# The state space of a decoder kernel: five of eight input products scaled on ScalarE and turned by TensorE, two products moved to GpSimd, and the experts' constants on another queue

## The chip, the cores and the metric

The kernel runs on one core of a Trainium2 chip. TensorE multiplies matrices and writes PSUM, VectorE (DVE), ScalarE (ACT) and GpSimd (POOL) work element by element on 128 partitions, SyncE (SP) issues transfers. GpSimd does not touch PSUM in this kernel. The metric is the device time of one launch in microseconds, lower is better.

## The reference

Two decoder layers on 4 sequences of 512 tokens of width 512, each with three parts (a state space, a latent attention and a mixture of experts; then a linear attention, a causal attention and routed heads). The change touches the first and the third part:

```python
# state space: B=4, L=512, I=1024 channels, N=16 states
dt = softplus(ts @ dt_proj_w.T + dt_proj_b)          # [b, l, i]
dA  = exp(dt[..., None] * A)                         # decay, [b, l, i, n]
dBx = (dt * u)[..., None] * Bm[:, :, None, :]        # input, [b, l, i, n]
h[t] = dA[t] * h[t-1] + dBx[t]                       # along l
y = einsum('blin,bln->bli', h, Cm) + D * u
y = y * silu(gate)
x = layernorm(x + y @ out_proj_w.T)
# experts: the 2 best of 8 for each token
scores = x @ Wg.T
topk_s, topk_i = top_k(scores, 2)                    # shares: softmax(topk_s)
y = sum over the chosen e of share * ((silu(x @ W1[e].T) * (x @ W2[e].T)) @ W3[e].T)
x = layernorm(x + y)
```

## The kernel before

`program` runs six stages one after the other; `state_space` is the first and `experts` the third. Each engine has a program of its own, in the order written out by hand, and semaphores say what is done.

**State space.** It takes the 4 sequences (`b`) one after the other. For each, TensorE projects x, VectorE does the causal convolution, ScalarE the nonlinear functions, VectorE finishes the softplus that gives `dt`; `u`, `gate` and `dt` then lie in SBUF with 128 channels on the partitions and 512 positions along the row, in 8 blocks of channels (`blk`). Then comes the loop: for each block eight *duos* (`j`), a duo being two of the 16 states, so 64 duos for a sequence (`g` counts them through all sequences, `n` counts the blocks). A duo goes through these steps:

- ScalarE makes the two decays, `exp(a * dt)`, 512 elements each (L381), into a ring of three.
- The input dt*u*B is made in one of two ways. For duos 0 and 4 (`OWN`) VectorE multiplies `dtu` with rows of B that a transfer has broadcast to all partitions (`own_inputs`, L445) and leaves it in SBUF. For the other six (`DIAG`) TensorE does it: `dtu` of the block has been turned by four transposes into `dtuT` with positions on the partitions (`turn`, L245; copied out by ScalarE, L371), and a product of `dtuT` with a diagonal matrix of B turns it back and scales it in one go (`inputs`, L258), four products of 256 columns with the two states interleaved, into PSUM. GpSimd builds the diagonal matrices ahead of the loop of each sequence (L410).
- VectorE scans: `h = decay * h + input`, twice (L461).
- GpSimd multiplies h with C (`product`, L398) into `hc`; for duo 3 (`MINE`) VectorE does. h and hc have two buffers each.
- TensorE adds both states of `hc` into the block's y in PSUM by a product with the identity (`sums`, L268).

Per block VectorE also makes `dtu` of the next block (`dt_u`, L435) and, some duos into the next block, takes y over (`finish`: u*D + y, L466, then times `gate`, L469). TensorE's order is: the input of the duo two ahead, then the sums of the duo before. At the end of a sequence come the output projection and the layernorm. An fp32 product runs in two passes, so the trace has two records for each; a transpose has one.

**Experts.** SyncE issues, on one queue, the identity, the four loads of x (1 MB each), ten small tables, two clears, all weights of the eight experts and then four copies of x to `acc`. TensorE starts when all eleven constants are there (`CONSTS`), turns x, computes the router's logits; VectorE makes the tables that say which token goes to which tile; GpSimd gathers the rows of each tile by indirect transfers from `x_src`, and TensorE runs the tiles. GpSimd starts its first gather when the table is ready and the four copies to `acc` are done (`copied`); later it adds each tile's result to `acc`, also by indirect transfers.

Of the kernel before, what the change touches and what calls it, by code (L numbers as in the profile page):

```python
# [10 lines left out]
ALU = mybir.AluOpType  # L11
# [3 lines left out]
P = 128  # L15
BANK = 512
# [52 lines left out]
OWN = (0, 4)  # L69
DIAG = tuple(j for j in range(DUOS) if j not in OWN)  # L70
MINE = (3,)


def state_space(nc, xT, x_rows, w_in, w_x, w_dt, w_out, conv_w, conv_b, dt_b, a_log, d_skip,
                ident, bc_dram, x_out):

# [3 lines left out]
    with ExitStack() as ctx:  # L80
# [17 lines left out]
        c_all, b_own = s.sb("c_all", [P, NSTATE, SEQ]), s.sb("b_own", [P, 2 * len(OWN), SEQ])  # L98
# [12 lines left out]
        decay, dbx_own = [work[:, 2 * i:2 * i + 2, :] for i in range(3)], work[:, 6:8, :]  # L111
        h, hc = ([w_in_sb[:, k, INNER:].rearrange("p (a n) -> p a n", a=2) for k in ks] for ks in ((0, 1), (2, 3)))
        res = diag[:, :, :, :, :].rearrange("p a j n i -> p (a j n i)")[:, 0:TB * D].rearrange("p (t n) -> p t n", t=TB)

        proj = s.ps("proj", [P, 2, BANK])
        dbx_ps = s.ps("dbx", [P, 2, TB, P, 2])
# [4 lines left out]
        bc_stored, stored, own_in = s.sem("bc_stored"), s.sem("stored"), s.sem("own_in")  # L121
# [7 lines left out]
        decay_ready, dbx_ready, own_ready = s.sem("decay_ready"), s.sem("dbx_ready"), s.sem("own_ready")  # L129
        h_ready, hc_pool, hc_dve, hc_summed = s.sem("h_ready"), s.sem("hc_pool"), s.sem("hc_dve"), s.sem("hc_summed")  # L130
# [30 lines left out]
        on_pe = [g for g in range(ALL) if g % DUOS in DIAG]  # L161
        rank_pe = {g: i for i, g in enumerate(on_pe)}
        mine = [g for g in range(ALL) if g % DUOS in MINE]
        others = [g for g in range(ALL) if g % DUOS not in MINE]
        rank_hc = {g: (hc_dve if group is mine else hc_pool, i + 1) for group in (mine, others) for i, g in enumerate(group)}

        def multiplied(eng, g):

            sem, n = rank_hc[g]
            eng.wait_ge(sem, n)  # L170
# [4 lines left out]
        def _(sp):  # L175
# [10 lines left out]
            for b in range(BATCH):  # L186
# [6 lines left out]

                for i, j in enumerate(OWN):
                    rows(b_own[:, 2 * i:2 * i + 2, :], 2 * j, 2, own_in)
# [10 lines left out]
                sp.wait_ge(dbx_ready, len(DIAG) * NBLK * (b + 1))  # L206
# [9 lines left out]
        def _(pe):  # L216
# [31 lines left out]
            def inputs(g):  # L248
                b, blk, j, n = parts(g)
                i = rank_pe[g]  # L250
                if i >= 2:
                    pe.wait_ge(h_ready, 2 * on_pe[i - 2] + 2)
                if j == DIAG[0]:
                    pe.wait_ge(turned, n + 1)
                    if blk == 0:
                        pe.wait_ge(diag_ready, TB * (b + 1))
# [2149 lines left out]
```

## Time and profile before

| | us |
|---|---|
| median of 3 runs | 4853.52 (4852.94 to 4857.38) |
| the profiled execution | 4850.11 |
| its span, first to last instruction | 4848.3 |
| mean granted TensorE clock | 0.952 of full speed |

| engine | busy us | share of the span |
|---|---|---|
| TensorE (PE) | 4257.0 | 88% |
| VectorE (DVE) | 2656.0 | 55% |
| ScalarE (ACT) | 1559.5 | 32% |
| GpSimd (POOL) | 1305.4 | 27% |

The state space takes about the first 1430 us of the span, and the experts those from about 3348 to 3794. The shares are means over six stages that have different limits, so what a change in one stage does has to be read from that stage. PEld is TensorE's loading of weights, which overlaps its products. In a row of groups, the shape after the names is partitions x elements, "mean ns" is that of one instruction, and after the last bar stands the idle time of the engine just ahead of the group, with what ended most of it. In a timeline, the first number is the start and the second the length of a run of `xN` like instructions, both in us.

### The profile page before, as it was taken

How to read it: one execution, taken by the hardware profiler on the slowest of the kernel's cores; microseconds unless marked ns; L12 is line 12 of the kernel's file. 1: busy time of each engine (PE TensorE's matmuls, PEld its weight loads, DVE VectorE, ACT ScalarE, POOL GpSimd, SP SyncE). 2: the span in 40 equal slices, each digit the busy share in tenths (PEclk: the TensorE clock that was granted, in tenths of full speed). 3: DMA queues.
4: the chain of work that ended last, by engine and by line, in shares of the span. 5: the costliest groups of instructions: out<-in, count | busy, mean ns of one | idle time of the engine just before them, and what ended most of it. 6: DMA issues, size and time to landing. Idle time of an engine off the chain costs nothing. (4 is left out here: it accounts for less than half of the span.)

```text
span 4848.3 us, 41200 instructions
## 1 busy us (share of the span) xinstructions
PE 4257.0 (88%) x14871; PEld 2134.0 (44%) x14871; DVE 2656.0 (55%) x3542; ACT 1559.5 (32%) x2863; POOL 1305.4 (27%) x674
## 2 busy tenths in 40 slices
PE   7888888898878999999999999995899697999455
PEld 3543544544543444444444444443565343444222
DVE  6977977977953444444454445443100344666655
ACT  4325325325323333333333333332122110555311
POOL 2642642633532222232223222220232010000000
PEclk9999999999999999999999999998899898999777
DMA  3001001001012111111111111103433301000200
GB/s 124 0 26 61 1 26 62 0 35 44 1 50 80 43 43 38 35 62 32 32 32 54 32 36 35 44 25 145 131 66 59 150 18 73 1 20 18 116 35 17
DMA packets 58610, 230.53 MB, mean 48 GB/s; under 512 B 8304, under 2 KB 10096, under 8 KB 46128
## 3 DMA queue, kind: packets, MB, share of 16 engines
q1 hardware_dynamic: 49680, 207.49, 11.9%
q0 software_dynamic: 8736, 20.45, 2.3%
q8 instruction: 122, 2.00, 0.2%
q14 instruction: 72, 0.59, 0.0%
HBM read 183.35 MB, written 44.56 MB: 47 GB/s over the span
## 5 line engine op out<-in xcount | busy, mean ns | idle before, releaser
L921 POOL TENSOR_TENSOR lat_prob<-lat_prob,lat_inv 128x1024 f32<-128x1024 f32 x256 | 479.5, 1894 | 1343.9 <-DVE lat_inv L957 1343.9
L398 POOL TENSOR_TENSOR ssm_w_in<-ssm_w_in,ssm_c_all 128x1024 f32<-128x1024 f32 x224 | 557.4, 2495 | 456.0 <-PE ssm_y L268 243.6
L268 PE MATMUL ssm_y<-ssm_w_in,ssm_id 128*128 128x512 f32 x1024 | 482.5, 598 | 11.7 <-DVE ssm_w_in L398 7.0
L258 PE MATMUL ssm_dbx<-ssm_diag,ssm_dtuT 128*128 128x256 f32 x1536 | 374.2, 387 | 112.5 <-DVE ssm_w_in L461 109.5
L461 DVE TENSOR_TENSOR_SCAN ssm_w_in<-ssm_work,ssm_dbx 128x512 f32<-128x512 f32 x384 | 442.7, 1201 | 49.4 <-ACT ssm_work L381 36.6
L770 PE MATMUL lat_proj<-lat_probT,lat_kv 128*128 128x512 f32 x1024 | 453.0, 595 | 0.0
L963 DVE COPY lat_probT<-lat_turned 128x512 f32<-128x512 f32 x256 | 176.8, 690 | 465.0 <-PE lat_turned L806 465.0
L860 ACT ACTIVATE lat_prob<-lat_score,lat_nmax 128x1024 f32<-128x1024 f32 x256 | 285.4, 1115 | 447.9 <-DVE lat_nmax L952 447.7
L381 ACT ACTIVATE ssm_work<-ssm_dt,ssm_a 128x512 f32<-128x512 f32 x512 | 331.2, 713 | 264.8 <-DVE ssm_w_in L461 264.7
L258 PEld LDWEIGHTS ssm_dbx<-ssm_diag,ssm_dtuT 128*128 128x128 f32 x1536 | 288.8, 191 | 253.1 <-DVE ssm_w_in L461 174.5
L952 DVE TENSOR_REDUCE lat_nmax<-lat_score 128x1 f32<-128x1024 f32 x256 | 301.4, 1219 | 136.2 <-PE lat_score L794 136.2
L806 PEld LDWEIGHTS lat_turned<-lat_id,lat_prob 128*128 128x128 f32 x2048 | 238.2, 142 | 168.9 <-issue 87.8
L770 PEld LDWEIGHTS lat_proj<-lat_probT,lat_kv 128*128 128x128 f32 x1024 | 189.5, 190 | 238.3 <-issue 238.3
L806 PE MATMUL lat_turned<-lat_id,lat_prob 128*128 128x128 f32 x2048 | 271.1, 276 | 22.2 <-POOL lat_prob L921 22.2
L268 PEld LDWEIGHTS ssm_y<-ssm_w_in,ssm_id 128*128 128x128 f32 x1024 | 192.6, 191 | 177.1 <-issue 137.8
L794 PE MATMUL lat_score<-lat_kr,lat_qr 64*128 64x512 f32 x1024 | 255.0, 616 | 0.7 <-ACT lat_qr L853 0.7
L227 PE MATMUL ssm_proj<-ssm_xT,ssm_w_in 128*128 128x512 f32 x512 | 227.2, 601 | 25.9 <-DMA ssm_id<-in_ident 12.4
L781 PE MATMUL lat_proj<-lat_fold_o,lat_mean 128*128 128x512 f32 x512 | 241.8, 596 | 0.7 <-ACT lat_mean L853 0.7
L738 PE MATMUL lat_proj<-lat_xT,lat_w_query 128*128 128x512 f32 x512 | 238.2, 608 | 0.0
L867 ACT COPY lat_probT<-lat_turned 128x512 f32<-128x512 f32 x256 | 150.4, 587 | 270.8 <-PE lat_turned L806 270.8
L744 PE MATMUL lat_proj<-lat_qh,lat_w_wide 128*128 128x512 f32 x384 | 198.0, 611 | 26.4 <-DVE lat_terms L943 25.5
L461 DVE TENSOR_TENSOR_SCAN ssm_w_in<-ssm_work 128x512 f32<-128x512 f32 x128 | 209.1, 1674 | 15.3 <-ACT ssm_work L381 5.2
(307 smaller groups left out, 5746.0 us busy)
## 6 DMA issues: line engine op xcount, KB each, us to landing
lat_w_query<-in_lat_query SPq DMA_DIRECT2D x32, 512.0 KB, 3.2
lat_w_rank<-in_lat_rank SPq DMA_DIRECT2D x32, 448.0 KB, 3.2
ssm_c_all<-bc_rows SPq DMA_DIRECT2D x12, 1024.0 KB, 9.9
lat_w_wide<-in_lat_wide SPq DMA_DIRECT2D x32, 384.0 KB, 3.0
lat_fold_o<-folds SPq DMA_DIRECT2D x24, 512.0 KB, 3.6
moe_up_w<-in_moe_up SPq DMA_DIRECT2D x8, 1408.0 KB, 19.6
ssm_w_in<-in_ssm_in SPq DMA_DIRECT2D x5, 2048.0 KB, 9.1
rou_route<-in_route SPq DMA_DIRECT2D x8, 1024.0 KB, 15.1
```

The costliest lines, as they stand in the source:

```text
L258: mm = pe.matmul(dbx_ps[:, i % 2, t, :, :].rearrange("p n a -> p (n a)"), dtuT[:, n % 2, t, :], diag[:, t, DIAG.index(j), :, :].rearrange( ...
L268: mm = pe.matmul(y_ps[:, n % 2, :], id_sb[:, :], hc[g % 2][:, i, :], start=(j == 0 and i == 0), stop=(j == DUOS - 1 and i == 1))
L381: act.activation(decay[g % 3][:, i, :], dt[:, blk, :], ACT.Exp, scale=a_sb[:, c:c + 1]).then_inc(decay_ready, 1)
L398: return eng.tensor_tensor(hc[g % 2], h[g % 2], c_all[:, 2 * j:2 * j + 2, :], ALU.mult)
L461: dve.tensor_tensor_scan(h[g % 2][:, i, :], decay[g % 3][:, i, :], sources[i], 0.0, ALU.mult, ALU.add).then_inc(h_ready, 1)
L770: mm = pe.matmul(out, kv[:, b % 2, k, :], probT[:, h, k, :], start=(k == 0), stop=(k == KT - 1))
L781: mm = pe.matmul(out, mean[:, h, t * P:(t + 1) * P], fold_o[:, u % 2, h, :], start=(h == 0), stop=(h == 1))
L794: mm = pe.matmul(score[:, h, half, :], qr[r:r + ROPE, u % 2, q * P:(q + 1) * P], kr[r:r + ROPE, u % 2, half * BANK:(half + 1) * BANK], sta ...
L806: mm = pe.transpose(turned[:, half, k * P:(k + 1) * P], prob[:, q % 2, h, (4 * half + k) * P:(4 * half + k + 1) * P], id_sb[:, :])
L860: act.activation(prob[:, q % 2, h, :], score[:, h, :, :].rearrange("p a n -> p (a n)"), ACT.Exp, bias=nmax[:, q, h:h + 1], accum_out=total ...
L921: pool.tensor_tensor(prob[:, q % 2, h, :], prob[:, q % 2, h, :], inv[:, q, h:h + 1].broadcast_to([P, CTX]), ALU.mult).then_inc(scaled, 1)
L952: dve.tensor_reduce(nmax[:, q, h:h + 1], score[:, h, :, :].rearrange("p a n -> p (a n)"), AX_X, ALU.max, negate=True).then_inc(max_done, 1)
```

## The change

In the state space, no duo's input is built by VectorE any more. Duos 1, 3 and 5 (`DIAG`) keep the diagonal product. For duos 0, 2, 4, 6 and 7 (`TURN`) ScalarE multiplies the turned `dtuT` with the two columns of B, eight multiplications of 128x128 by a per-partition factor (`scale`), into a ring of two buffers `scaled_sb`, and TensorE turns the result back by eight transposes into PSUM, the two states each in a bank of its own. All eight duos go through TensorE's `inputs`. The product with C is GpSimd's for all duos. h, hc and the decays have rings of three. GpSimd also makes `dtu` of the next block, behind duo 0, and the product with `gate` (`closed`), behind duo 3 of the next block. TensorE turns `dtu` of the next block at duo 3, and ScalarE copies it out behind the decays of duo 6. The loads of B rows are gone, and the diagonal matrices are half as many.

In the experts, ten constants are issued by ScalarE on its own queue; TensorE starts with three of them (`gates_in`: identity, `regroup`, `w_gate`) and waits for the other eight (`consts_in`) only ahead of the counting. GpSimd waits for the copies to `acc` behind its first five gathers instead of ahead of them.

The diff, cut to its core:

```diff
-OWN = (0, 4)
-DIAG = tuple(j for j in range(DUOS) if j not in OWN)
-MINE = (3,)
+DIAG = (1, 3, 5)
+TURN = tuple(j for j in range(DUOS) if j not in DIAG)
+RING = 3
...
-        decay, dbx_own = [work[:, 2 * i:2 * i + 2, :] for i in range(3)], work[:, 6:8, :]
+        decay = [work[:, 2 * i:2 * i + 2, :] for i in range(RING)]
...
-        dbx_ps = s.ps("dbx", [P, 2, TB, P, 2])
+        dbx_ps = s.ps("dbx", [P, 2, 2 * BANK])
...
             def inputs(g):
                 b, blk, j, n = parts(g)
-                i = rank_pe[g]
-                if i >= 2:
-                    pe.wait_ge(h_ready, 2 * on_pe[i - 2] + 2)
...
+                if g >= 2:
+                    pe.wait_ge(h_ready, 2 * (g - 2) + 2)
+                if j in DIAG:
                     pe.wait_ge(turned, n + 1)
...
+                    pe.wait_ge(diag_ready, TB * (b + 1))
+                    for t in range(TB):
+                        mm = pe.matmul(dbx_ps[:, g % 2, 2 * t * P:2 * (t + 1) * P], dtuT[:, n % 2, t, :],
+                                       diag[:, t, DIAG.index(j), :, :].rearrange("p n a -> p (n a)"), start=True, stop=True)
+                else:
+                    r = rank[g]
+                    for i in range(2):
+                        pe.wait_ge(scaled, 2 * r + i + 1)
+                        for t in range(TB):
+                            mm = pe.transpose(dbx_ps[:, g % 2, i * BANK + t * P:i * BANK + (t + 1) * P], scaled_sb[:, r % 2, i, t, :],
+                                              id_sb[:, :])
                 mm.then_inc(dbx_ready, 1)
...
-                    if j == 4 and blk + 1 < NBLK:
+                    if j == 3 and blk + 1 < NBLK:
                         turn(NBLK * b + blk + 1)
...
+                def scale(g):
+                    if g % DUOS not in TURN:
+                        return
+                    j, n = parts(g)[2:]
+                    r = rank[g]
+                    act.wait_ge(turned, n + 1)
+                    if r >= 2:
+                        act.wait_ge(dbx_ready, turning[r - 2] + 1)
+                    for i in range(2):
+                        for t in range(TB):
+                            ins = act.mul(scaled_sb[:, r % 2, i, t, :], dtuT[:, n % 2, t, :], bT[:, t, 2 * j + i:2 * j + i + 1])
+                        ins.then_inc(scaled, 1)
+
                 turned_out(NBLK * b)
+                start, end = NBLK * DUOS * b, NBLK * DUOS * (b + 1)
+                scale(start)
                 act.wait_ge(dt_ready, NBLK // 2 * (b + 1))
...
+                    if g + 1 < end:
+                        scale(g + 1)
+                    if j == 6 and blk + 1 < NBLK:
                         if n >= 1:
-                            act.wait_ge(dbx_ready, len(DIAG) * n)
+                            act.wait_ge(dbx_ready, DUOS * n)
                         turned_out(n + 1)
...
+            def closed(n):
+                blk = n % NBLK
+                pool.wait_ge(y_taken, n + 1)
+                pool.tensor_tensor(gate[:, blk, :], u[:, blk, :], gate[:, blk, :], ALU.mult).then_inc(y_done, 1)
...
+                for g in range(NBLK * DUOS * b, NBLK * DUOS * (b + 1)):
+                    blk, j, n = parts(g)[1:]
+                    pool.wait_ge(h_ready, 2 * g + 2)
+                    if g >= RING:
+                        pool.wait_ge(hc_summed, g - RING + 1)
...
+                    pool.tensor_tensor(hc[g % RING], h[g % RING], c_all[:, 2 * j:2 * j + 2, :], ALU.mult).then_inc(hc_ready, 1)
+                    if j == 0 and blk + 1 < NBLK:
+                        if n >= 1:
+                            pool.wait_ge(proj_full, at((n - 1) // NBLK, "turn", (n - 1) % NBLK) + 1)
+                        pool.tensor_tensor(dtu[:, (n + 1) % 2, :], dt[:, blk + 1, :], u[:, blk + 1, :], ALU.mult).then_inc(dtu_ready, 1)
+                    if j == 3 and blk:
+                        closed(n - 1)
+                closed(NBLK * b + NBLK - 1)
...
-                for i, j in enumerate(OWN):
-                    rows(b_own[:, 2 * i:2 * i + 2, :], 2 * j, 2, own_in)
...
@@ experts @@
-CONSTS = 11
+CONSTS = 8
...
-            for dst, src in ((iota_sb, iota), (gate_sb, w_gate), (segment_sb, segment), (full_sb, full_tiles)):
-                sp.dma_start(dst[:, :, :], src).then_inc(consts_in, 16)
-            for dst, src in ((row_sb, row_id), (before_sb, before), (spare_sb, spare_id), (lane_sb, lane), (step_sb, step_of),
-                             (regroup_sb, regroup)):
-                sp.dma_start(dst[:, :], src).then_inc(consts_in, 16)
...
-            pe.wait_ge(consts_in, CONSTS * 16)
+            pe.wait_ge(gates_in, 3 * 16)
...
             pe.wait_ge(both_ready, 1)
+            pe.wait_ge(consts_in, CONSTS * 16)
...
+            act.dma_start(regroup_sb[:, :], regroup).then_inc(gates_in, 16)
+            act.dma_start(gate_sb[:, :, :], w_gate).then_inc(gates_in, 16)
+            for dst, src in ((iota_sb, iota), (segment_sb, segment), (full_sb, full_tiles)):
+                act.dma_start(dst[:, :, :], src).then_inc(consts_in, 16)
+            for dst, src in ((row_sb, row_id), (before_sb, before), (spare_sb, spare_id), (lane_sb, lane), (step_sb, step_of)):
+                act.dma_start(dst[:, :], src).then_inc(consts_in, 16)
...
             pool.wait_ge(spare_in, 2 * 16)
-            pool.wait_ge(copied, 4 * 16)
...
             for j in range(XG):
                 gather(j)
+            pool.wait_ge(copied, 4 * 16)
```

## Rows read from the trace of the kernel before

**Rows 1.** By stage: stretch, length, busy PE, PEld, DVE, ACT, POOL; PEclk; DMA share; GB/s.
```profile
131.10:305.70 174.60, 153.25 (x511) 93.56 (x510) 162.13 (x134) 64.98 (x102) 107.40 (x43) 1.00 0.00 1
...
3350.00:3420.00 70.00, 33.21 (x196) 27.68 (x196) 21.82 (x92) 12.63 (x22) 0.00 (x0) 0.60 1.02 377
```

**Rows 2.** The page's costliest groups: line, engine, operation | busy, mean ns | idle.
```profile
L398 POOL TENSOR_TENSOR ssm_w_in<-ssm_w_in,ssm_c_all 128x1024 f32<-128x1024 f32 x224 | 557.4, 2495 | 456.0 <-PE ssm_y L268 243.6
...
L461 DVE TENSOR_TENSOR_SCAN ssm_w_in<-ssm_work,ssm_dbx 128x512 f32<-128x512 f32 x384 | 442.7, 1201 | 49.4 <-ACT ssm_work L381 36.6
...
L381 ACT ACTIVATE ssm_work<-ssm_dt,ssm_a 128x512 f32<-128x512 f32 x512 | 331.2, 713 | 264.8 <-DVE ssm_w_in L461 264.7
...
L461 DVE TENSOR_TENSOR_SCAN ssm_w_in<-ssm_work 128x512 f32<-128x512 f32 x128 | 209.1, 1674 | 15.3 <-ACT ssm_work L381 5.2
```

**Rows 3.** Groups by line and shape, first 1500 us: input built by VectorE, diagonal matrices.
```profile
L445 DVE TENSOR_TENSOR ssm_work<-ssm_dtu,ssm_b_own 128x1024 f32<-128x1024 f32 x64 | 118.9, 1857 | 0.1
...
L410 POOL TENSOR_TENSOR ssm_diag<-ssm_id,ssm_bT 128x768 f32<-128x768 f32 x32 | 66.9, 2124 | 321.9 <-ACT ssm_bT L359 321.9
```

**Rows 4.** GpSimd: two products in a row (timeline, start and length); 512 elements (groups).
```profile
332.26 4.65 POOL L398 TENSOR_TENSOR ssm_w_in<-ssm_w_in,ssm_c_all 128x1024 f32<-128x1024 f32 x2 [1.48 <-PE ssm_y L268]
...
L1579 POOL TENSOR_TENSOR lin_q_pos<-lin_qT,lin_row 128x512 f32<-128x512 f32 x16 | 20.3, 1266 | 246.8 <-ACT lin_qT L1558 246.8
```

**Rows 5.** What TensorE waited for from 131 to 306: us, times, longest.
```profile
PE ssm_dbx L258 <- DVE ssm_w_in L461: 20.0, 12, 1.8
```

**Rows 6.** Timeline of TensorE in one block, and of transposes in the next stage.
```profile
146.58 1.88 PE L268 MATMUL ssm_y<-ssm_w_in,ssm_id 128*128 128x512 f32 x4
...
148.30 1.89 PE L258 MATMUL ssm_dbx<-ssm_diag,ssm_dtuT 128*128 128x256 f32 x8
...
1721.55 1.04 PE L806 MATMUL lat_turned<-lat_id,lat_prob 128*128 128x128 f32 x8
...
1722.42 1.88 PE L770 MATMUL lat_proj<-lat_probT,lat_kv 128*128 128x512 f32 x4
```

**Rows 7.** Timeline of VectorE: first scans and end of the first sequence's loop.
```profile
106.39 2.34 DVE L461 TENSOR_TENSOR_SCAN ssm_w_in<-ssm_work 128x512 f32<-128x512 f32 x2 [1.30 <-ACT ssm_work L381]
...
330.82 2.33 DVE L461 TENSOR_TENSOR_SCAN ssm_w_in<-ssm_work,ssm_dbx 128x512 f32<-128x512 f32 x2 [0.21 <-POOL ssm_w_in L398]
...
338.98 0.75 DVE L466 SCALAR_TENSOR_TENSOR ssm_u<-ssm_u,ssm_d,ssm_y 128x512 f32<-128x512 f32 x1 [5.84 <-PE ssm_y L268]
...
339.77 0.69 DVE L469 TENSOR_TENSOR ssm_gate<-ssm_u,ssm_gate 128x512 f32<-128x512 f32 x1
```

**Rows 8.** ScalarE: timeline ahead of the first scans; operations with per-partition operand.
```profile
103.18 0.60 ACT L366 ACTIVATE ssm_gate<-ssm_proj 128x512 f32<-128x512 f32 x1 [2.46 <-PE ssm_proj L227]
...
105.56 5.01 ACT L381 ACTIVATE ssm_work<-ssm_dt,ssm_a 128x512 f32<-128x512 f32 x8
...
L1900 ACT ACTIVATE cau_prob<-cau_score,cau_nmax 128x512 f32<-128x512 f32 x64 | 43.6, 690 | 5.7 <-DVE cau_nmax L1963 5.2
...
L1900 ACT ACTIVATE cau_prob<-cau_score,cau_nmax 128x128 f32<-128x128 f32 x64 | 23.1, 370 | 3.3 <-DVE cau_nmax L1963 3.2
```

**Rows 9.** Experts' opening: timeline, and the issues and landings of x and its copies.
```profile
3363.47 5.55 PE L1127 MATMUL moe_out<-moe_id,moe_x 128*128 128x128 f32 x24 [25.73 <-DMA moe_regroup<-in_moe_regroup]
...
L1092 SPq DMA_DIRECT2D moe_x<-rows x4: 424/430/737, 3348.6 to 3350.0; - x4
...
DMA to landing us min/median/max: 5.1/14.8/20.4
...
3391.28 5.48 SPq L1105 DMA_DIRECT2D moe_down_w<-in_moe_down  x1
...
3411.26 0.17 DVE L1359 CAST moe_table<-moe_table_f 128x39 int32<-128x39 f32 x1
...
3423.59 1.26 POOL L1275 DMA_INDIRECT moe_ring<-rows,moe_table  x1 [111.35 <-DMA acc<-moe_x]
...
3427.45 1.08 PE L1172 MATMUL moe_turn<-moe_id,moe_ring 128*128 128x128 f32 x4 [16.58 <-DMA moe_ring<-rows,moe_table]
```

More of the change, by code:

```diff
@@ L159, in parts @@
             return g // (NBLK * DUOS), g // DUOS % NBLK, g % DUOS, g // DUOS
[L161 to L170, printed above, removed]
+        turning = [g for g in range(ALL) if g % DUOS in TURN]
+        rank = {g: i for i, g in enumerate(turning)}
         block = ctx.enter_context(nc.Block())
@@ L265, in sums @@
                     pe.wait_ge(y_taken, n - 1)
[L266 removed]
+                pe.wait_ge(hc_ready, g + 1)
                 for i in range(2):
[L268 removed]
+                    mm = pe.matmul(y_ps[:, n % 2, :], id_sb[:, :], hc[g % RING][:, i, :], start=(j == 0 and i == 0),
                                    stop=(j == DUOS - 1 and i == 1))
@@ L297, in _ @@
                 start = NBLK * DUOS * b
-                mine_pe = [g for g in on_pe if g // (NBLK * DUOS) == b]
-                inputs(mine_pe[0])
-                inputs(mine_pe[1])
+                inputs(start)
+                inputs(start + 1)
                 for g in range(start, start + NBLK * DUOS):
                     blk, j = parts(g)[1:3]
-                    if j == 4 and blk + 1 < NBLK:
+                    if j == 3 and blk + 1 < NBLK:
                         turn(NBLK * b + blk + 1)
-                    if g in mine_pe and mine_pe.index(g) + 2 < len(mine_pe):
-                        inputs(mine_pe[mine_pe.index(g) + 2])
+                    if g + 2 < start + NBLK * DUOS:
+                        inputs(g + 2)
                     if g > start:
@@ L506, in _ @@
                 start = NBLK * DUOS * b
-                own_inputs(start)
                 for g in range(start, start + NBLK * DUOS):
@@ L510, in _ @@
                     scan(g)
-                    if g + 1 < start + NBLK * DUOS and (j + 1) % DUOS in OWN:
-                        own_inputs(g + 1)
-                    if j == 1 and blk + 1 < NBLK:
-                        dt_u(n + 1)
                     if j == 2 and blk:
                         finish(n - 1)
-                    if j - 1 in MINE:
-                        product(dve, g - 1).then_inc(hc_dve, 1)
                 finish(NBLK * b + NBLK - 1)
```

88 lines of the change are left out of this document (26 added, 62 removed).

## The prediction, made before the change was run

> **What bounds the kernel now.** I read the table by stages first. In six whole blocks of the first sequence's state loop (131.1 to 305.7, 29.1 us a block) VectorE is busy 162 of 174.6 us, TensorE 153, GpSimd 107, ScalarE 65, with TensorE at full clock (1.00, so 2.4 GHz) and no DMA traffic to speak of [rows 1]. So VectorE is nearly full, and the reader should ask what fills it. In the costliest groups a scan costs 1.20 us when its addend lies in PSUM and 1.67 us when it lies in SBUF, on the same 512 elements; the duos whose input VectorE builds itself are those of 1.67, and building them costs 1.86 us for 1024 elements [rows 2, 3]. GpSimd's product is 2.50 us in the mean, but two in a row, with VectorE in PSUM scans, take 4.65, so 2.33 each [rows 2, 4]: engines that both work from SBUF hold each other up. The waits say the rest: TensorE stands still 20.0 us in these six blocks, 3.3 a block, for scans that VectorE has not finished [rows 5]. The loop is bound by VectorE, with TensorE close behind; the other engines have room.
>
> **TensorE after the change.** From the starts of one block: the four records (two products of 512 columns, two passes each) that add a duo into y take 146.58 to 148.30, 1.72 us, where the last record's own end is 0.16 later; the eight records that make a duo's input by a diagonal take 1.89 with that end, so 1.73; eight transposes of 128x128 in the next stage take 1721.55 to 1722.42, 0.87 [rows 6]. Before, a block is 8 x 1.72 + 6 x 1.73 + 0.44 (four transposes of dt*u) = 24.6. After, three diagonal duos and five turned ones: 8 x 1.72 + 3 x 1.73 + 5 x 0.87 + 0.44 = 23.7. Bounds for a transposed duo: 0.87 back to back, 1.04 if the end of the last record is waited for [rows 6]; I take 0.87, as two duos' groups adjoin work that doesn't depend on them.
>
> **VectorE.** Removed from a block: two builds (2 x 1.86), dt*u, the product of duo 3, the gate product, and the longer SBUF scans. Left are 16 scans and one fused take-over of y (0.75 [rows 7]). One scan from PSUM takes 1.20 and two in a row 2.33 [rows 2, 7], so 1.13 from start to start and 2.26 a duo: 8 x 2.26 + 0.75 = 18.8 us. That a scan reads a contiguous bank instead of every second element I price at nothing: the row of 1.67 is for SBUF, the PSUM row 1.20 is the nearer; a gain there would be hidden by TensorE.
>
> **GpSimd.** Eight products at 2.33 and two new operations of 512 elements at 1.27 each [rows 4]: 21.2 us a block. Its new wait for the take-over of y stands ahead of the product of duo 4; TensorE and later the scan three duos on wait for that product, but there is slack: in TensorE's order the sums of duo g come behind the input of duo g+3, which waits for scan g+1 (2.26 after scan g) and takes 0.87 or 1.73, while product g takes 2.33 from scan g on. So it is at least 0.8 us early, and what the two operations of 1.27 put in its way is given back by a pace of 2.6 to 3.5 us a duo against 2.33. At the last block of a sequence the gate product is 1.27 instead of 0.69 in the open.
>
> **ScalarE.** Sixteen decays, eight of which take 5.01 us with 0.71 for the last, so 0.614 from start to start; the copy of turned dt*u (512 elements, taken as a decay, 0.6); and 40 new scalings of 128 elements by a per-partition factor, which the trace doesn't have [rows 8]. With a per-partition operand 512 elements cost 0.690 and 128 elements 0.370, so 0.83 ns an element [rows 8]. A decay of 0.713 [rows 2] shortened by 384 elements is 0.713 - 0.320 = 0.393 long and starts 0.614 - 0.320 = 0.294 after the last. These are the bounds, 0.294 if scalings overlap as decays do and 0.393 if not; I take 0.294 since both are the same form from SBUF to SBUF. Then a block costs 9.8 + 0.6 + 40 x 0.294 = 22.2, at 0.393 it costs 26.1. Its new waits (dt*u turned; the buffer of two turned duos before) have been met by then, since two turned duos lie between; queued behind them are the next decays, for which VectorE waits.
>
> **Sum of the state space.** TensorE, 23.7, is the longest, so it sets the block; nothing in the loop asks it to stand still: the input of duo g+2 waits for scan g, which with 2.26 of VectorE in 2.6 to 3.5 of TensorE a duo is done in time. From the first scan to the last: eight blocks of 23.7 = 189.6, less what lies outside (the first turn, two inputs, the last three sums, 8.2), plus the wait for the first two scans (3.7) and the last scan (2.4): 187.5. It was 106.39 to 333.15 = 226.8. Tail to the end of the last gate product: 2.33 + 1.9 + 0.75 + 1.27 and 0.15 of hand-offs = 6.4, it was 7.3 (333.15 to 340.46) [rows 7]. Ahead of it, the first duo's eight scalings (2.35 us) now stand between the copy that follows the last gate (103.18) and the first decay (105.56) [rows 8], uncovered. A sequence gains 226.8 + 7.3 - 187.5 - 6.4 - 2.35 = 37.8, four gain 151. The diagonal matrices go from 32 to 16 instructions of 2.1 us, ahead of the loop [rows 3]; they hold up VectorE's softplus there, but TensorE's last gate projection, for which ScalarE waits 2.46 [rows 8], is what comes last ahead of the decays. I count 0, at most 1 us a sequence. The two broadcasts of B rows dropped from SP's queue (512 KB each, by their shapes) count 0: the loop shows a DMA share of 0.00 and no wait for them [rows 1].
>
> **The experts' opening.** TensorE's first transposes begin at 3363.47, released by the last of ten constants behind the x loads on one queue; the x loads are issued from 3348.6 on and the quickest takes 5.1 us to land, so 3353.7 for the first [rows 9]. With three constants wanted instead of eleven, two of them first on their queue, the opening starts some 9.5 us earlier, and with it the table (ready 3411.5, then 3402). The gathers then wait only for the table, not until 3423.59 for the copies [rows 9]. Next in line are the weights: the last issue at 3391.28 plus 20.4, the longest landing of the transfers around it, is 3412, and the early gathers add some 2 us. TensorE's first gathered tile moves from 3427.45 to about 3414: gain 13. Bounds: 0 if something else holds the gathers, 18 if nothing does after the gather's 4 us. The first scatter now waits behind five gathers for the copies, at about 3426; it has its data some 20 us after the first tile, so that wait is covered.
>
> In the 70 us from 3350 the DMA engines are full (share 1.02 [rows 1]), so nothing there lands sooner for being issued elsewhere; only order and waits can gain. The Trainium skill's page "Trainium Kernel Development and Optimization", section Key Constraints, says the same of queues: those of SP, ACT and POOL share 16 DMA engines, and issuing from several saves issue time alone. By that rule taken alone this edit would give nothing and the time would be about 4702.
>
> **Total.** 4850.1 (span 4848.3) - 151 - 13 = 4686 against the profiled execution, which is 3.4 below the median of the runs shown; against the median, 4853.5 - 164 = **4689**.
>
> **Rivals.**
> 1. *ScalarE binds.* The scalings don't overlap: 0.393 each, a block of 26.1, 2.4 more than forecast; 32 blocks, +77: 4766. For it: a shorter operation leaves less to overlap. Against it: the 0.1 by which decays overlap doesn't look like a share of their length. The Trainium skill ("ScalarE: Activation LUTs", section Rules for kernel authors) budgets about 0.3 us per ACTIVATE with a pointer operand and 0.83 ns per element; that is 0.406 for a scaling, and by an estimate from it a block would be near 28.5 and the time near 4820. The trace's slope agrees, but its decays come every 0.614, where that budget has 0.725.
> 2. *The hand-off remains.* TensorE still stands 3.3 us a block for scans, as now [rows 5], since inputs still wait for the scan two duos back: 27.0 a block, +106: 4795. Against it: that wait came from VectorE being full, which it won't be.
> 3. *Slower: the small scaling is dear.* One mechanism: each of the 40 operations costs over (29.1 - 10.4) / 40 = 0.47 us, because of its per-partition factor or its waits. At 0.6 a block is 34.4, 5.3 over now, +170 less the experts' 13: about 5010. No row of one ScalarE operation on 128 elements is that long (0.370).
> 4. *The experts' edit does nothing*, since full DMA engines hold gathers and weights as long as before: 4702.
>
> **Numbers.** About 10 us (0.2%) is what a measurement can tell here. Forecast 0.58, rival 4 0.09, rival 1 0.13, rival 2 0.12, rival 3 0.05; 0.03 for within 0.2%, if the costs of rivals 1 and 2 add up near the old block. So faster 0.92, same 0.03, slower 0.05. The forecast and rivals 4 and 1 hold 0.80: 4670 (the upper bounds of the experts' part and of the opening's softplus) to 4770.
>
> **What would show it.** In the changed profile: blocks of 23.7 us; TensorE without a wait for scans or scalings in the loop; scans of 1.20 all alike; GpSimd products at 2.33; scalings some 0.29 apart; the first scan of a sequence 2.4 later against the last gate; the first transposes of the experts at about 3354 less what the state space gained, the first gathered tile about 13 us earlier against the stage's start. I am wrong if scalings come 0.36 apart or more (then ScalarE's 24.8 sets the block), if TensorE waits for products, or if gathers crawl among the weights.

## The result and the profile after

The changed kernel takes 4690.28 us, the median of 4 runs (4688.52 to 4697.52), where the kernel before took 4853.66 on the same chip (4852.94 to 4857.38): a ratio of 0.9665, 95% interval 0.9648 to 0.9681. The profiled execution is 4688.69, its span 4686.9. The forecast was 4689.

The length of each stage, from the first transfer that it issues to the first of the next, says where the time went. These are the rows of the changed kernel that carry it (first and last start us), and the table beside the same rows of before:

```profile
L649 SPq DMA_DIRECT2D lat_id<-in_ident x1: 336/336/336, 1292.5 to 1292.5; - x1
L1083 SPq DMA_DIRECT2D moe_id<-in_ident x1: 338/338/338, 3200.2 to 3200.2; - x1
L1439 SPq DMA_DIRECT2D lin_id<-in_ident x1: 333/333/333, 3637.0 to 3637.0; - x1
L1747 SPq DMA_DIRECT2D cau_id<-in_ident x1: 333/333/333, 3940.6 to 3940.6; - x1
L2073 SPq DMA_DIRECT2D rou_id<-in_ident x1: 333/333/333, 4390.8 to 4390.8; - x1
```

| stage | before | after | difference |
|---|---|---|---|
| state space (ssm) | 1442.5 | 1292.5 | -150.0 |
| latent attention (lat) | 1905.7 | 1907.7 | +2.0 |
| experts (moe) | 446.2 | 436.8 | -9.4 |
| linear attention (lin) | 302.1 | 303.6 | +1.5 |
| causal attention (cau) | 456.2 | 450.2 | -6.0 |
| last stage (rou) | 295.6 | 296.1 | +0.5 |

Two stages were edited, and they hold 159.4 of 161.4 us. The others drift: over all kernels run here the causal attention, whose code no kernel changes, takes 450.2 to 457.3. Its 6 us can be put down to no edit.

**The loop.** Seven blocks of the first sequence's state loop, and 70 us of the experts' opening, in the columns of [rows 1]:

```profile
119.80:285.90 166.10, 166.10 (x701) 106.21 (x700) 135.06 (x120) 157.89 (x407) 146.73 (x69) 1.00 0.00 1
3202.00:3272.00 70.00, 33.77 (x200) 28.13 (x200) 21.51 (x92) 13.08 (x23) 5.33 (x5) 0.60 1.02 363
```

TensorE was busy 153 of 174.6 us; now it is busy all the time, and the list of its waits in this stretch, which named 20.0 us for scans [rows 5], is empty. VectorE has gone from 93% to 81%, ScalarE from 37% to 95%, GpSimd from 62% to 88%. The costliest groups, as [rows 2, 3] had them:

```profile
L463 DVE TENSOR_TENSOR_SCAN ssm_w_in<-ssm_work,ssm_dbx 128x512 f32<-128x512 f32 x342 | 398.4, 1208 | 110.5 <-issue 85.2
L427 POOL TENSOR_TENSOR ssm_w_in<-ssm_w_in,ssm_c_all 128x1024 f32<-128x1024 f32 x171 | 404.5, 2366 | 156.0 <-DVE ssm_w_in L463 154.0
L380 ACT ACTIVATE ssm_scaled<-ssm_dtuT,ssm_bT 128x128 f32<-128x128 f32 x1280 | 389.9, 389 | 24.6 <-PE ssm_dbx L256 24.5
L408 POOL TENSOR_TENSOR ssm_gate<-ssm_u,ssm_gate 128x512 f32<-128x512 f32 x32 | 40.7, 1271 | 11.6 <-DVE ssm_u L468 11.6
L431 POOL TENSOR_TENSOR ssm_dtu<-ssm_dt,ssm_u 128x512 f32<-128x512 f32 x28 | 35.9, 1281 | 0.0
L417 POOL TENSOR_TENSOR ssm_diag<-ssm_id,ssm_bT 128x768 f32<-128x768 f32 x16 | 34.4, 2181 | 312.5 <-ACT ssm_bT L356 312.5
```

All scans are now of the short kind, and GpSimd's product has gone from 2.50 us in the mean to 2.37. In the timeline of TensorE, a turned duo starts its neighbour 0.87 us later and a diagonal one 1.73, as [rows 6] had it:

```profile
143.59 0.60 PE L238 MATMUL ssm_proj<-ssm_id,ssm_dtu 128*128 128x128 f32 x4
144.02 1.89 PE L249 MATMUL ssm_dbx<-ssm_diag,ssm_dtuT 128*128 128x256 f32 x8
145.75 1.88 PE L266 MATMUL ssm_y<-ssm_w_in,ssm_id 128*128 128x512 f32 x4
147.47 1.04 PE L256 MATMUL ssm_dbx<-ssm_id,ssm_scaled 128*128 128x128 f32 x8
148.34 1.88 PE L266 MATMUL ssm_y<-ssm_more,ssm_id 128*128 128x512 f32 x4
...
167.32 0.60 PE L238 MATMUL ssm_proj<-ssm_id,ssm_dtu 128*128 128x128 f32 x4
```

From turn to turn: 167.32 - 143.59 = 23.73 us a block.

**The ends of a sequence**, against [rows 7, 8], in the timeline of all engines (brackets: idle time just before, and what ended it):

```profile
101.83 0.60 ACT L363 ACTIVATE ssm_gate<-ssm_proj 128x512 f32<-128x512 f32 x1 [2.46 <-PE ssm_proj L220]
102.32 0.58 ACT L368 COPY ssm_dtuT<-ssm_proj 128x512 f32<-128x512 f32 x1
102.94 2.44 ACT L380 ACTIVATE ssm_scaled<-ssm_dtuT,ssm_bT 128x128 f32<-128x128 f32 x8
...
106.69 2.56 ACT L393 ACTIVATE ssm_work<-ssm_dt,ssm_a 128x512 f32<-128x512 f32 x4
107.55 4.55 DVE L463 TENSOR_TENSOR_SCAN ssm_w_in<-ssm_work,ssm_dbx 128x512 f32<-128x512 f32 x4 [6.66 <-ACT ssm_work L393]
...
293.14 2.33 DVE L463 TENSOR_TENSOR_SCAN ssm_w_in<-ssm_work,ssm_dbx 128x512 f32<-128x512 f32 x2 [0.26 <-issue]
...
299.98 0.75 DVE L468 SCALAR_TENSOR_TENSOR ssm_u<-ssm_u,ssm_d,ssm_y 128x512 f32<-128x512 f32 x1 [4.50 <-PE ssm_y L266]
300.80 1.26 POOL L408 TENSOR_TENSOR ssm_gate<-ssm_u,ssm_gate 128x512 f32<-128x512 f32 x1 [2.90 <-DVE ssm_u L468]
302.21 29.40 PE L312 MATMUL ssm_proj<-ssm_w_out,ssm_gate 128*128 128x512 f32 x64 [2.28 <-POOL ssm_gate L408]
```

Eight scalings take 2.44 us. From the first scan's start to the last's end it is 187.9 us, and 6.6 more to the end of the gate product. The last row is new to the argument: the out-projection took 27.70 before and takes 29.40. TensorE's clock is granted at half there (1.2 GHz), behind its idle 2.28 us; before, the idle was 1.66 us and the clock stayed. Slices of 2 us, columns as above:

```profile
302.00:304.00 2.00, 1.79 (x3) 0.82 (x4) 0.00 (x0) 0.00 (x0) 0.07 (x1) 0.72 0.98 395
304.00:306.00 2.00, 2.00 (x4) 0.70 (x3) 0.00 (x0) 0.00 (x0) 0.00 (x0) 0.50 1.02 422
306.00:308.00 2.00, 2.00 (x6) 1.02 (x5) 0.00 (x0) 0.00 (x0) 0.00 (x0) 0.93 0.48 197
```

**The experts**, against [rows 9]. Times against the stage's own start (3348.17 before, 3200.18 after):

```profile
3206.40 5.17 PE L1115 MATMUL moe_out<-moe_id,moe_x 128*128 128x128 f32 x24 [16.64 <-DMA moe_gate<-in_moe_gate]
...
3223.76 0.19 DVE L1301 COPY moe_logit<-moe_up 128x32 f32<-128x32 f32 x1 [22.74 <-DMA moe_step_of<-in_moe_step]
...
3256.29 0.17 DVE L1354 CAST moe_table<-moe_table_f 128x39 int32<-128x39 f32 x1
...
3257.43 1.26 POOL L1269 DMA_INDIRECT moe_ring<-rows,moe_table  x1 [93.14 <-DVEq L1355]
...
3270.29 1.09 PE L1161 MATMUL moe_turn<-moe_id,moe_ring 128*128 128x128 f32 x4 [14.39 <-DMA moe_down_w<-in_moe_down]
```

First transposes +6.2 (it was +15.3), table +56.1 (+63.1), first gather +57.3 (+75.4), first gathered tile +70.1 (+79.3). The tile is now released by the last down weight, not by its gather. VectorE's first copy of logits hardly moved, +23.6 (+23.9): it waits for all eight constants, and the last of them lands at +23.6, where on SP's queue it had landed at +14.6. The last weight lands at +70.0 (+64.7).

### The profile page after: what moved, and what is told of

It is laid out like the page before. It is cut to its first block and busy times, and to the rows that moved or that the text cites. A ratio compares the mean times of both kernels' runs of the same rounds, so it can differ in the third digit from the quotient of the medians.

```text
span 4686.9 us, 43707 instructions
## 1 busy us (share of the span) xinstructions
PE 4213.8 (90%) x15383; PEld 2130.0 (45%) x15383; DVE 2396.9 (51%) x3386; ACT 1921.9 (41%) x4143; POOL 1392.4 (30%) x750
## 5 line engine op out<-in xcount | busy, mean ns | idle before, releaser
L463 DVE TENSOR_TENSOR_SCAN ssm_w_in<-ssm_work,ssm_dbx 128x512 f32<-128x512 f32 x342 | 398.4, 1208 | 110.5 <-issue 85.2
L427 POOL TENSOR_TENSOR ssm_w_in<-ssm_w_in,ssm_c_all 128x1024 f32<-128x1024 f32 x171 | 404.5, 2366 | 156.0 <-DVE ssm_w_in L463 154.0
L380 ACT ACTIVATE ssm_scaled<-ssm_dtuT,ssm_bT 128x128 f32<-128x128 f32 x1280 | 389.9, 389 | 24.6 <-PE ssm_dbx L256 24.5
L266 PE MATMUL ssm_y<-ssm_w_in,ssm_id 128*128 128x512 f32 x684 | 321.1, 593 | 0.0
L463 DVE TENSOR_TENSOR_SCAN ssm_more<-ssm_work,ssm_dbx 128x512 f32<-128x512 f32 x170 | 198.2, 1208 | 53.1 <-issue 43.3
L427 POOL TENSOR_TENSOR ssm_more<-ssm_more,ssm_c_all 128x1024 f32<-128x1024 f32 x85 | 201.0, 2365 | 62.6 <-DVE ssm_more L463 61.6
L256 PEld LDWEIGHTS ssm_dbx<-ssm_id,ssm_scaled 128*128 128x128 f32 x1280 | 151.0, 143 | 103.2 <-issue 86.7
```

Source lines behind the costliest of these rows:

```text
L266: mm = pe.matmul(y_ps[:, n % 2, :], id_sb[:, :], hc[g % RING][:, i, :], start=(j == 0 and i == 0), stop=(j == DUOS - 1 and i == 1))
L380: ins = act.mul(scaled_sb[:, r % 2, i, t, :], dtuT[:, n % 2, t, :], bT[:, t, 2 * j + i:2 * j + i + 1])
L427: pool.tensor_tensor(hc[g % RING], h[g % RING], c_all[:, 2 * j:2 * j + 2, :], ALU.mult).then_inc(hc_ready, 1)
L463: dve.tensor_tensor_scan(h[g % RING][:, i, :], decay[g % RING][:, i, :], source, 0.0, ALU.mult, ALU.add).then_inc(h_ready, 1)
```

## The experiments

Each kernel ran five times (the experts' part alone ten) and has a profile. "Changed" is the kernel of the result; where no other is named, an edit is made to it. Ratios are to the kernel before, measured beside on the same chip; the groups of experiments ran on different chips. Stages and timelines are those of the one profiled execution of each kernel.

### The two halves

The first takes the state-space part of the change alone, the second the experts' part alone (the hunks of the diff).

> The change's state space with the experts of before. My theory from the two traces: the state-space stage shrinks by 150.0 us (1442.5 to 1292.5) whatever the experts do, and the experts' stage stays at 446: some 4700, 9 above the changed kernel. The attention stage behind the experts was 6.0 us shorter after the change without an edit of its own; if that belongs to the state space's part, it shows here as well (456 to 450), if it belongs to the experts' part it does not (4704), and if it shows in neither or at random it is drift between executions. Rival: the two parts hide each other, then this kernel lies near 4690 or well over 4704.

> The experts' edit with the state space of before. My theory: the stage goes from 446.2 to 436.8, first transposes some 9 us earlier, table 7 us earlier, first gathered tile 9 us earlier and released by the down weights: 4853.7 - 9.4 = 4844, or 4838 if the 6 us of the attention stage come from this edit. The prediction's 13 would be 4841 with the first tile 13 us earlier. Rival, full DMA engines let nothing gain: 4854 with the first tile where it was.

State space alone: 4699.84 us, ratio 0.9686 (0.9673 to 0.9700); its stages are 1293.9 and 446.7. Experts alone: 4839.32, ratio 0.9975 (0.9965 to 0.9984); 1442.6 and 437.0, first tile at +69.7. The halves don't touch each other. The causal attention took 450.4 and 452.8, so its 6 us follow neither.

### What sets the block: four and two diagonal duos

```diff
-DIAG = (1, 3, 5)
+DIAG = (1, 3, 5, 7)      # second kernel: (2, 5)
```

> Four duos by diagonals and four turned, instead of three and five. TensorE gets 1.73 - 0.87 = 0.86 us more work a block, ScalarE eight scalings less (2.3 us). Theory that TensorE's own records set the block: 23.73 + 0.86 = 24.6 us, 32 blocks, +27.5: 4718. Rival, that ScalarE, busy 157.89 of 166.10 us, sets the pace through the scalings that TensorE turns: the block falls or stays, 4615 to 4690. Rival, that the scans' hand-off sets it: no change, 4690.

> Two duos by diagonals and six turned. TensorE's records come to 23.73 - 0.86 = 22.9 us a block; ScalarE gets eight scalings more, 2.34 us on a busy 22.6: 24.4 (by the sum of starts, 16 x 0.614 + 48 x 0.292 + 0.55) to 24.9. Theory: the two engines lie within about 1 us of each other, so now ScalarE sets the block, 24.4 to 24.9, 4711 to 4728, and TensorE waits for scalings about 1.5 to 2 us a block. Rival, that ScalarE has room to spare and only TensorE counts: 22.9, 4663.

Both are slower than the changed kernel: 4714.80 (ratio 0.9718, 0.9705 to 0.9731) and 4708.42 (0.9704, 0.9691 to 0.9717). The same stretch in their profiles, four diagonal duos first, then two:

```profile
119.80:285.90 166.10, 166.10 (x676) 107.20 (x675) 130.40 (x115) 138.52 (x338) 142.84 (x68) 1.00 0.00 1
```

```profile
119.80:285.90 166.10, 159.83 (x681) 97.58 (x681) 130.31 (x116) 166.10 (x444) 144.06 (x68) 1.00 0.00 1
```

With four, TensorE stays full and ScalarE falls to 83%; turns of dt*u come every 24.58 us, the expected 24.6. With two, ScalarE is the full engine, TensorE waits 5.5 us for scalings, and turns come every 24.31: a little less than the 24.4 to 24.9 expected, with 0.8 us of waiting a block for 1.5 to 2. TensorE sets the changed block. ScalarE is next: busy 157.89 / 7 = 22.6 of 23.73 us in the changed kernel, and the whole 24.31 with one more turned duo. The kernel with four was expected 3 us slower than it was, and its stage (1311.9) grew by 19.4 us, not 27.5. Its first block is not one that TensorE sets: it takes 17.0 and 17.8 us from the first turn to the second, where the changed kernel's first sequence takes 18.2. And two of its four out-projections kept the clock, 1.7 us each.

### The products on GpSimd

One kernel puts dt*u and every gate product back on VectorE, the other only the last gate product of each sequence; this is the second one's edit.

```diff
+dve.wait_ge(y_taken, NBLK * b + NBLK)
+dve.tensor_tensor(gate[:, NBLK - 1, :], u[:, NBLK - 1, :], gate[:, NBLK - 1, :], ALU.mult).then_inc(y_done, 1)
```

> dt*u and the gate product back on VectorE, everything else as changed. Theory that TensorE alone sets the block: VectorE gets 2 x 0.69 us a block on a busy 19.3 of 23.73, GpSimd loses 2.55, the block stays 23.7; only the end of a sequence gains, where the gate product costs 0.69 instead of 1.27 and TensorE's idle before the out-projection falls from 2.28 to about 1.7 us: 4 x 0.6, with TensorE's clock kept there 4 x 2.3: 4681 to 4688. Rival: the moves to GpSimd matter, because VectorE's order delays a scan behind the take-over of y; then TensorE waits for scans and the kernel is slower than 4690 by 8 or more.

> Only the last gate product of each sequence on VectorE; the loop is untouched. The out-projection starts 0.6 us sooner. Theory that a longer idle of TensorE ahead of it (2.28 us, 1.66 before the change) costs it the full clock for the first microseconds: the clock stays 1.00 after the shorter idle, the out-projection is 27.7 instead of 29.4 us, 4 x 2.3 = 9 us gain: 4681. Rival, that the clock falls for another reason: 4 x 0.6, 4688, with rows of 0.5 still there behind 302 us.

4689.90 (ratio 0.9667, 0.9654 to 0.9680) and 4683.91 (0.9655, 0.9642 to 0.9669), where 4681 to 4688 and 4681 were expected. By the ratio neither can be told from the changed kernel, but all five runs of the second (4684.89 at most) lie below all of the changed kernel (4688.52 at least). The stages are 1286.0 and 1285.1; the five profiles with the changed state space as it is have 1289.6 to 1294.3. By the trace, the way from a sequence's first turn to its out-projection is 200.3 and 200.0 us in the first sequence, 200.6 in the changed kernel: that is about the tail's 0.6. A block takes 23.75 and 23.73, so the loop doesn't care on which engine the two products are. The out-projection keeps its clock in all eight sequences. In the second kernel:

```profile
303.48 27.71 PE L312 MATMUL ssm_proj<-ssm_w_out,ssm_gate 128*128 128x512 f32 x64 [1.66 <-DVE ssm_gate L513]
```

### The first duo by a diagonal

```diff
-DIAG = (1, 3, 5)
+DIAG = (0, 2, 4)
```

> Diagonal duos 0, 2, 4 instead of 1, 3, 5: the same work in the block, but no scalings ahead of the first decay of a sequence. The first scan comes 2.4 us sooner against the last gate; the block stays 23.7. Theory that the scalings are a serial piece of the opening: the later duos still ask ScalarE for scalings, so 1.5 us of 2.4 remain, and up to 1.2 more if TensorE keeps its clock there: 1.5 to 2.7 a sequence, 4679 to 4684. Rival: the first block is set by other things, 4690.

4679.47, ratio 0.9647 (0.9634 to 0.9660), as expected. The first decay stands right behind the copy and the table load, before all scalings:

```profile
102.97 0.58 ACT L368 COPY ssm_dtuT<-ssm_proj 128x512 f32<-128x512 f32 x1
103.56 1.28 ACT L393 ACT_TABLE_LOAD   x1
...
104.86 1.33 ACT L393 ACTIVATE ssm_work<-ssm_dt,ssm_a 128x512 f32<-128x512 f32 x2
105.79 2.33 DVE L463 TENSOR_TENSOR_SCAN ssm_w_in<-ssm_work,ssm_dbx 128x512 f32<-128x512 f32 x2 [4.23 <-PE ssm_dbx L249]
```

From the first turn to the out-projection it is 198.5 instead of 200.6. So of the 2.44 us of scalings in the open, 2.1 come back by the choice of duo alone. Three of its four out-projections kept the clock as well, and the stage is 1280.0; that the edit has to do with their clock isn't shown, as the idle ahead of them is the same 2.27 us.

### TensorE kept busy in its idle time

```diff
+def idle(n, side=1):
+    for i in range(n):
+        pe.transpose(y_ps[:, side, i % TB * P:(i % TB + 1) * P], id_sb[:, :], id_sb[:, :])
```

> TensorE transposes the identity into an unused bank of y where it would stand idle: 18 times ahead of the first input of a sequence, 12 times ahead of the third, 16 times ahead of the out-projection. No result uses them. Theory that the clock falls because TensorE stood idle: PEclk stays 1.00 from 104 to 118 and from 302 to 308 us, the diagonal inputs take 1.89 instead of 2.87 and 3.20, the first block ends some 1.2 us sooner, the out-projection takes 27.7 instead of 29.4: 4 x 2.9 = 12 us gain, 4679. Rival, that the clock falls for another reason (the burst of transfers at 104 to 106 us): 4690 with the same rows of 0.5.

4687.84, ratio 0.9666 (0.9653 to 0.9680): not the 12 us. Half of the theory holds. The out-projection is back at full clock in all four sequences:

```profile
304.52 27.70 PE L321 MATMUL ssm_proj<-ssm_w_out,ssm_gate 128*128 128x512 f32 x64 [0.53 <-POOL ssm_gate L417]
```

At the loop's start the clock stays at 1.00 up to 114 us, where it was 0.50 from 106 to 108 and from 112 to 114, and that gains nothing: first turn to out-projection is 200.6 as before. ScalarE's scalings and decays set the first duos there, not TensorE's clock. Behind 114 us it fell after all (0.57 from 114 to 116, and the second diagonal input took 3.46 us). The kernel with diagonal duos 0, 2, 4 closes that gap: at the start of its first sequence's loop the clock stayed at 1.00, at that of its second it fell (0.62 from 424 to 428, a diagonal input of 2.93 us instead of 1.89), and both take 198.5 us to the out-projection.

The 4 x 1.7 us of the out-projections don't show in the stage, 1292.7. The first turn of this run came 2.3 us later. In the other sequences the projection to low rank (u times w_x, from which dt comes), which follows an idle of TensorE of 4.00 us, took 10.03 to 10.15 us where it takes 8.80 in the changed kernel: the slices from 364 to 370 us have a clock of 0.50, 0.50, 0.50, against 0.58, 0.57, 1.00. So most of what the out-projection got back was lost there. Over all kernels this projection took 9.67 us or more behind 15 of 25 out-projections at full clock, and 8.59 to 8.80 behind the other ten and behind all 17 whose clock had fallen. Why the two hang together isn't shown.

### The experts' opening: three edits

The first kernel has the changed state space and only the moved wait of the experts' edit, with all constants on SP's queue. The second loads all up weights ahead of the down weights, each kind with a semaphore of its own. The third holds the copies of x back.

```diff
+pool.wait_ge(copied, 4 * 16)      # first: behind the five gathers, not ahead
...
+pe.wait_ge(up_loaded, EXPERTS * 16)      # second: ahead of the first tile's products
+if j == 1:
+    pe.wait_ge(w_loaded, 2 * EXPERTS * 16)
...
+sp.wait_ge(w_loaded, 3 * EXPERTS * 16)      # third: ahead of the copies
```

> The changed state space; of the experts' edit only the wait for the copies is moved behind the first five gathers, the eleven constants stay on SP's queue behind the x loads (compare with the state-space-only kernel, 4699.8, and the changed one, 4690.3). Theory that the weights' landing sets the first tile: the table is ready at +63 as before the change, the gathers go out then and land some 8 us later, the first gathered tile is at +71 to +72 instead of +79.3: 7 to 8 of the 9.5 us, some 4692, and the constants' move is worth 1 to 2. Rival, that the opening's earlier start carries the gain: first tile near +76 or later, 4696 to 4700.

> All up weights are loaded ahead of the down weights and counted on their own; the first tile waits for the up weights alone, the first down product for the rest. Theory that the last down weight holds the first tile: it now waits for the gathers only, issued at +57 and 7.4 us from issue to landing, so it starts at +65 instead of +70.1, and the stage is 5 us shorter, 436.8 to 432: 4685. Rival, that the gathers land no earlier than the weights because the engines are full: 4690, first tile at +70.

> The copies of x into the accumulator are issued only when all weights have landed. Theory that transfers of one queue come in order: the weights land where they did, +70, and nothing changes up to there; the copies land some 25 us later than the weights, near +95, so the first scatter, at +90 before, waits a few us, which the ring of three outputs covers: 4690. Rival, that the copies take bandwidth from the last weights: first tile 3 to 6 us earlier, 4684 to 4687.

| kernel | us | ratio (95%) | first gather | first tile | stage |
|---|---|---|---|---|---|
| changed | 4690.28 | 0.9665 (0.9648 to 0.9681) | +57.3 | +70.1 | 436.8 |
| gathers only | 4693.77 | 0.9684 (0.9670 to 0.9697) | +64.4 | +71.7 | 439.3 |
| up weights first | 4690.45 | 0.9672 (0.9658 to 0.9685) | +61.9 | +69.3 | 436.3 |
| copies after weights | 4690.41 | 0.9677 (0.9663 to 0.9690) | +56.7 | +69.2 | 436.2 |

By time the last two are the changed kernel; the stages and waits tell more. Of the 9.9 us between the state space alone (446.7) and the changed kernel, the moved wait alone gives 7.4, as expected, and the constants' queue 2.5. That 2.5 is no larger than drift: nine profiles with the changed experts have stages of 433.6 to 437.0, all of them below 439.3. The copies don't hold the weights up: first tile and releaser are as they were. They themselves landed at +80.5, not near +95 as expected, so no scatter waited. With the up weights first, theory and rival were both half right: the first tile no longer waits for weights but for its gather, which gains nothing, since the table is 5 us later (+60.8). VectorE's wait for the last constant, in this kernel and then in the changed one (us in total, times, longest), with TensorE's wait for the first tile:

```profile
DVE moe_logit L1304 <- DMA moe_step_of<-in_moe_step: 27.4, 1, 27.4
...
PE moe_turn L1161 <- DMA moe_ring<-rows,moe_table: 8.9, 1, 8.9
```

```profile
DVE moe_logit L1301 <- DMA moe_step_of<-in_moe_step: 22.7, 1, 22.7
...
PE moe_turn L1161 <- DMA moe_down_w<-in_moe_down: 14.4, 1, 14.4
```

In full DMA engines the weights that come sooner take their time from the constants: the last one lands 4.7 us later. Constants in the order in which VectorE needs them, together with the up weights first, was not tried.

### Both gains together

Diagonal duos 0, 2, 4, and the last gate product on VectorE.

> The two edits that gained, together: diagonal duos 0, 2, 4, and the last gate product of each sequence on VectorE. If they add up as their traces say (2.1 us a sequence from the loop's start, 0.6 from the product, and up to 1.7 from TensorE's clock in the out-projection, of which either edit may already have part): 2.7 to 4.4 a sequence, 4673 to 4679. Rival: the earlier first scan is lost at the end of the loop once the product is faster, 4680 to 4684.

4679.04 (4676.15 to 4682.52), ratio 0.9644 (0.9628 to 0.9660), at the upper end of what was expected if the gains add up. The trace has both gains (first turn to out-projection 197.8 and 198.5 without the product's move; all out-projections at full clock; stage 1278.7), but its time is that of diagonal duos 0, 2, 4 alone within the intervals. Here too the low-rank projections took part of it back: 9.85, 9.73 and 9.67 us in the second to fourth sequence, where diagonal duos 0, 2, 4 alone have 8.74 to 8.80 us. Either beats the changed kernel by some 0.2%: the ratios' intervals overlap, but every run of either (4682.52 at most) lies below every run of the changed kernel (4688.52 at least), and so do their stages.

## Why the prediction was right, and where not

**TensorE's block** was forecast at 23.7 and is 23.73. The three prices, 1.72, 1.73 and 0.87, are in the timeline, and the two kernels with four and two diagonals confirm that TensorE sets the block. The waits for scans are gone, so rival 2 falls.

**ScalarE's scaling** was bounded at 0.294 and 0.393 from start to start, and taken at 0.294. It is 0.389 long, and eight take 2.44, so (2.44 - 0.389) / 7 = 0.293 from start to start: scalings overlap by the same 0.1 us as decays do. Rivals 1 and 3 fall with it. The Trainium skill ("ScalarE: Activation LUTs", Rules for kernel authors) budgets some 0.3 us for an ACTIVATE with a pointer operand and 0.83 ns an element, an estimate of 0.406 for this one. That is near the measured length of 0.389, but a row of them goes at 0.293, and the pace of the row is what a block pays. (The prediction's own step from that estimate, 4.8 us a block more over 32 blocks, gives 4843, not its 4820.) With six turned duos ScalarE did bind, so rival 1's mechanism was one duo away.

**VectorE and GpSimd** had room, as said (81% and 88% busy). The 1.67 us that the prediction read as the price of an addend in SBUF is a mean of two kinds. Of those 128 scans before the change, 79 ran beside no GpSimd instruction and took 1.21 us, as from PSUM; the 49 that overlapped one took 2.42 in the mean:

```profile
L461 DVE TENSOR_TENSOR_SCAN ssm_w_in<-ssm_work x128: 1191/1224/3355, 106.4 to 1389.4; 128x512 f32<-128x512 f32 x128
```

So the dear ones are among those beside GpSimd, and an addend in SBUF alone costs nothing; the prediction's sum doesn't use the 1.67. The move of the two products to GpSimd was no part of the gain: back on VectorE, the block is the same. It costs 0.6 us a sequence at the tail, which the sum had, and through the longer idle there the out-projection's clock, which the sum didn't have.

**The sum of a sequence.** First scan to last scan 187.9 (forecast 187.5), tail 6.6 (6.4), last gate to first decay 4.86, 2.48 more than before (2.35). The softplus opening, counted 0 and at most 1, gave 0.7: the gate projections in it follow each other 8.1 us apart instead of 8.8 (94.66 - 86.57 against 96.00 - 87.21), in every sequence of every kernel with the changed state space (8.8 in the two with the old one). One term was missing, the out-projection's clock: -1.7 a sequence. Those terms come to 226.8 - 187.9 + 0.7 - 2.5 + 0.7 - 1.7 = 36.1 a sequence, 144 for four, where 37.8 and 151 were forecast and the stage gained 150.0. The remaining 6 us are in no term of the sum. Of them 3.3 lie in the projections to low rank of the second to fourth sequence, which took 10.11, 9.81 and 9.76 us before and 8.80 each after, behind the same idle of 4.00 us. Another 1.8 lie in these sequences' way from the first turn to the out-projection, 38.1, 37.4 and 37.5 us shorter, against 37.1 in the first sequence. The rest is ahead of the first turn. So the state space's total agrees partly by chance: the missing clock loss (4 x 1.7) and these 6 us, neither foreseen, nearly cancel.

**The experts** are where a term was mis-sized: 13 forecast, 9.4 measured. The first transposes are 9.1 earlier (9.5 forecast). The table should have followed by 9.5 and is 7.0 earlier, since VectorE still waits for all eight constants; that step was overlooked, and the longer wait with up weights first shows the link. It decided nothing here, because the next step failed too: the weights were to land at +64 to +66, with 2 us for the early gathers in it, and land at +70.0. Before the change they landed at +64.7, so the 2 us put on them for the early gathers is the term that was too small: the difference is 5.3. In the four kernels whose first gather goes out at +61.9 or later (before, state space alone, gathers only, up weights first) the last weight lands at +64.7 to +65.2; in the ten whose first gather goes out at +56.3 to +57.3 it lands at +66.8 to +70.2. One of the four, up weights first, has the constants on ScalarE's queue, so that queue alone doesn't make the weights late; but its weights come in another order too, and early gathers with the constants left on SP's queue were not tried. The gathers crawl as well, the prediction's own sign of being wrong: the first took 7.9 us to land, where it had taken 3.7.

Rival 4, the edit that does nothing, is refuted by the experts' part alone, at 0.9975. The rule named beside it, of the Trainium skill ("Trainium Kernel Development and Optimization", Key Constraints), says that the queues share 16 DMA engines and more queues save issue time alone. It agrees with the trace: the share is 1.02 over those 70 us before and after, 7.4 of 9.9 us came from a wait and at most a few from the other queue, and what was pulled ahead with the up weights pushed the constants back. What the rival had wrong is that a wait could still be moved.

**The total** came out at 163 for 164 forecast, in part by luck. In the profile the state space gave 150.0 for 151, with two unforeseen terms in it that nearly cancel, the experts 9.4 for 13, and stages that no edit touches another 2.0. The mechanism of both parts was right; the experts' size was not, nor was the lower bound of 4670, which lies 10 us below what the two terms named for it give (4689 - 5 - 4 = 4680).

## What to carry to other kernels

Price TensorE's chain by start-to-start times from the timeline, then check the next engine by the same kind of price: here three diagonals beat two and four, and there two engines are within 5% of each other. Work that is covered inside a loop lies open at its head: choose which iterations carry it so that the first doesn't, which gave 2.1 us a sequence for two changed lines. Where DMA engines are full, gain by moving a wait or an order, and look at what the pulled-ahead transfer pushes back: here the weights that the first tile waits for came 5 us later. And when the clock of one piece comes back, read the next piece behind an idle before booking the gain.

## What the runs showed of the hardware

- TensorE's granted clock may fall to 0.50 behind a short idle, and whether it does varies. Behind 2.3 us of idle ahead of the out-projection it fell in 22 of 32 sequences, over the eight kernels whose last gate product is on GpSimd and whose idle isn't filled; the 64 products then start over 28.8 us instead of 27.1. Behind 1.66 us it fell in none of 20 (five kernels whose last gate product is on VectorE), and in none of 4 behind 0.53.
- The scan from a contiguous bank of PSUM takes as long as from every second element: 1.208 us in the mean of the changed kernel's 320 against 1.207 of its 192.
- A scan of 512 elements from SBUF took 1.21 us alone and up to 3.36 beside a GpSimd instruction, in the kernel before.
- GpSimd's product of 1024 elements is 2.37 us beside scans from PSUM, 2.41 with dt*u and the gate products back on VectorE, and 2.50 in the mean when VectorE also built inputs in SBUF [rows 2].
